# Experts' gates by way of DRAM and VectorE instead of TensorE, in the FFN stage of an attention and mixture-of-experts kernel

## The chip, the cores and the metric

The kernel runs on one core of one Trainium2 chip, in one launch. The metric is the device time in microseconds of one execution; three runs of the kernel before are shown. The engines are called PE (TensorE; PEld is its weight load), DVE (VectorE), ACT (ScalarE), POOL (GpSimd) and SP (SyncE, which here issues all DMAs). Each works through its own instructions in order and waits on semaphores that the others raise.

## The reference

Input x is 4 x 1024 tokens of 128 features, float32. The first half adds causal attention with 16 heads to x. The second half, which the change touches, adds a mixture-of-experts FFN to the result, for all 4096 tokens:

```
y    = layernorm(x)                                # no weights
enc  = sigmoid(y @ enc_W + enc_b)                  # 128 -> 256
cont = enc @ s2c_W + s2c_b                         # 256 -> 64
p    = softmax(tanh(cont @ rW1 + rb1) @ rW2 + rb2) # 8 experts
gates = the two largest of p over their sum, 0 elsewhere
h_e  = relu(cont @ We1[e] + be1[e])                # 64 -> 128, every expert
o_e  = h_e @ We2[e] + be2[e]                       # 128 -> 64
out  = sum over e of gates[e] * o_e
moe  = sigmoid(out @ c2s_W + c2s_b)                # 64 -> 256
dec  = sigmoid(moe @ dec_W + dec_b)                # 256 -> 128
x    = x + (layernorm(dec) * ln_g + ln_b)
```

## The kernel before

The attention works through 32 steps (4 batches of 8 pairs of heads). The FFN follows: `each_chunk` runs over 8 chunks (NC) of 512 tokens (CH), each of 4 tiles (TC) of 128; the first and the last chunk are written out, the six between run in a loop of two. Features lie on partitions and tokens along the free axis, except where a layer norm or the gates need tokens on partitions. The chunks are pipelined in software: in the body for chunk c each engine does the experts of chunk c, makes norm, encode, cont, router, logits and gates of chunk c+1 (the norm's turn even of c+2), and finishes chunk c-1 (c2s, decode, last layer norm, store). Nothing plans the order: it is the order of the calls in each engine's `chunk` function, and every handover is a semaphore count.

PE's chunk body, in order: two hidden layers, the first c2s of c-1, the gate turn, the encode of c+1, the second c2s, then gates, hidden layers and experts by pairs, with cont, decode, router, logits and the norm's turn between them.

- Gates: DVE computes them from the logits in `gates_1` (three small operations) and, after an exponential on ACT, in `gates_2` (twelve), with tokens on partitions. `pe_gate_turn` turns them; ACT's `gates_high` and DVE's `dve_gates_low` split them into two parts of reduced width; `pe_gates` then spreads each expert's row over 128 partitions by a matmul with the selection matrix SPREAD, which POOL builds once.
- Experts: `pe_hidden` puts an expert's hidden layer into one of two PSUM banks, ACT's `hidden` evacuates it with bias and relu, `dve_gate` multiplies it by the spread gates, and `pe_experts` adds two experts at a time into bank Z, even experts in partitions 0 to 63 and odd ones in 64 to 127. After the fourth pair it adds the gated bias, and ACT's `experts` copies Z to O.
- Finish of c-1: `pe_c2s` twice, ACT's `out_hidden`, `pe_decode`, DVE's `dve_decoded`, ACT's `decoded`, DVE's `dve_out_stats`, ACT's `out_deviation` (a square root, for which ACT loads another table), DVE's `dve_out_norm`, POOL's `finish` (three passes) and SP's `store`.

DVE's body has the gates of four experts first, then `dve_low` of c+1, `dve_decoded` of c-1, two more gates, `dve_out_stats` of c-1, and `gates_1` and `gates_2` of c+1 with the last two gates among their steps; `dve_out_norm` ends it. ACT's body ends with the eighth `hidden`, then:

```
if first:
    f_deviations(act, 1)
else:
    out_deviation(c - 1)
if not last:
    turn_of(c + 2)
experts(c)
```

`turn_of(k)` copies the turned norm of chunk k from PSUM to YT, which `pe_encode(k)` reads one chunk later.

Of the kernel before, what the change touches and what calls it, by code (L numbers as in the profile page):

```python
# [48 lines left out]
GSTEPS = 14  # L49
# [6 lines left out]
def build_program(nc, a, out):  # L56
    with ExitStack() as ctx:
# [9 lines left out]
        v_dram = nc.dram_tensor("v_scratch", (2, P, S), F32, kind="Internal").ap()  # L67
        rcp_dram = nc.dram_tensor("rcp_scratch", (2, 2, P // TR * TC, TR), F32, kind="Internal").ap()
# [85 lines left out]
        C2SB, BE2 = BV[:, 32:34], BV[:, 64:128]  # L154
        WE1 = WF[:, 0:S].rearrange("p (e h) -> p e h", e=E)
        RW1 = WF[:, S:S + P]
        BE2H, BE2L = WF[:, S + P:S + P + M], WF[:, S + P + M:S + 2 * P]
        SPREAD = KL[0][:, 0, :].rearrange("p (e m) -> p e m", e=E)
        GSTACK = KL[0][:, 1, P:P + CH]
# [14 lines left out]
        GP = tiled(PRS[:, 0:CH])  # L174
        small = lambda i, n=TC * E: PRS[:, CH + i:CH + i + n]
        twice = lambda x: x[:, :, 0:2 * LOW].rearrange("p t (r e) -> p t r e", r=2)[:, :, :, 0:E]
# [6 lines left out]
        H, GH, O, SMT = F[0:2], F[2:6], F[6], F[7:9]  # L183
# [15 lines left out]
        GB = [SP_[0][:, 0:CH], SP_[0][:, CH:S]]  # L199
        A0, A1 = SP_[1][:, 0:CH], SP_[1][:, CH:S]  # L200
# [36 lines left out]
        f_gates = sem("f_gates"); f_gt = sem("f_gt"); f_ghigh = sem("f_ghigh"); f_glow = sem("f_glow"); f_spread = sem("f_spread")  # L237
        f_h = sem("f_h"); f_g = sem("f_g"); f_relu = sem("f_relu"); f_gh = sem("f_gh"); f_w2 = sem("f_w2"); f_o = sem("f_o")
# [97 lines left out]
        def _(sp):  # L336
# [55 lines left out]
            def load_ffn():  # L392
# [7 lines left out]
                for dst, src in [(WE1_RAW[r], a["We1"].rearrange("e m h -> m e h")) for r in (slice(0, M), slice(M, P))] + \  # L400
# [12 lines left out]
                         (BE1, a["be1"].rearrange("e h -> h e")), (BE2[0:E], a["be2"]),  # L413
                         (BE2[LOW:LOW + E], a["be2"])]:
# [10 lines left out]
            with sp.Fori(0, NC) as c:  # L425
                store(c)
            sp.wait_ge(stored, NC * DMA)
# [34 lines left out]
        def _(gp):  # L462
# [75 lines left out]
            def finish(c):  # L538

                gp.wait_ge(g_y, c + 1)  # L540
                gp.tensor_tensor(PRO, NRM, LNG.unsqueeze(1).broadcast_to([P, TC, D]), ALU.mult).then_inc(nrm_free, 1)
                gp.wait_ge(nrm_free, c + 2)
                gp.tensor_tensor(OUT, PRO, LNBB.unsqueeze(1).broadcast_to([P, TC, D]), ALU.add).then_inc(f_shifted, 1)
                gp.wait_ge(f_shifted, c + 1)
                gp.tensor_tensor(OUT, OUT, X[:, bass.ds(c * TC, TC), :], ALU.add).then_inc(f_out, 1)
                gp.wait_ge(stored, (c + 1) * DMA)
            gp.wait_ge(f_weights, 1)
            gp.tensor_tensor(SPREAD[0:2 * LOW], IDENT[0:2 * LOW, 0:E].unsqueeze(2).broadcast_to([2 * LOW, E, P]),
                             IDENT[0:2 * LOW, LOW:LOW + E].unsqueeze(2).broadcast_to([2 * LOW, E, P]), ALU.add).then_inc(f_spread, 1)
# [6 lines left out]
            gp.memset(PRO[:, 0, 0:1], 0.0).then_inc(nrm_free, 1)  # L556

            def chunk(c, par, first, last):
# [213 lines left out]
        def pe_gate_turn(pe, c):  # L772

            pe.wait_ge(f_gates, c + 1)
            wait(pe, f_gh, c * E - 1)
            for k in range(TC):
                last = pe.transpose(GB[0][:, k * P:(k + 1) * P], GP[:, k, :], IDENT[:, :])
            last.then_inc(f_gt, 1)


# [6 lines left out]
        def pe_gates(pe, c, e):  # L787

            if e == 0:
                pe.wait_ge(f_glow, c + 1)  # L790
            wait(pe, f_gh, c * E + e - 1)
            pe.matmul(GB[e % 2], SPREAD[0:2 * LOW, e, :], GSTACK[0:2 * LOW], start=True, stop=True).then_inc(f_g, 1)  # L792

        def pe_experts(pe, c, p):

            pe.wait_ge(f_gh, c * E + 2 * p + 2)
            if p == 0:
                wait(pe, f_o, c)
            for e in (2 * p, 2 * p + 1):
                last = pe.matmul(Z[(e % 2) * M:(e % 2 + 1) * M, :], W2[:, e, :], GH[e % 4], start=(p == 0), stop=(e == E - 1))  # L800
            if p == E // 2 - 1:
                for be2 in (BE2H, BE2L):
                    last = pe.matmul(Z[0:M, :], be2[0:2 * LOW], GSTACK[0:2 * LOW], start=False, stop=be2 is BE2L)
            last.then_inc(f_w2, 1)
# [17 lines left out]
        def _(pe):  # L822
# [18 lines left out]
            pe.wait_ge(f_weights, 7)  # L841
# [19 lines left out]

            def chunk(c, par, first, last):
                for e in (0, 1):
                    pe_hidden(pe, c, par, e)
                if not first:
                    pe_c2s(pe, c - 1, 0)
                pe_gate_turn(pe, c)
                if not last:
                    pe_encode(pe, c + 1)
                if first:  # L870
                    pe.wait_ge(f_spread, 1)
                    pe.wait_ge(out_copied, STEPS * 2)
                else:
                    pe_c2s(pe, c - 1, 1)
                for e in (0, 1):
                    pe_gates(pe, c, e)
                for e in (2, 3):
                    pe_hidden(pe, c, par, e)
                if not last:
                    pe_cont(pe, c + 1)  # L880
                for e in (2, 3):
                    pe_gates(pe, c, e)
                pe_experts(pe, c, 0)
                if not first:
                    pe_decode(pe, c - 1)
                for e in (4, 5):
                    pe_hidden(pe, c, par, e)
                if not last:
                    pe_router(pe, c + 1, 1 - par)
                for e in (4, 5):  # L890
                    pe_gates(pe, c, e)
                pe_experts(pe, c, 1)
                if not last:
                    pe_logits(pe, c + 1)
                for e in (6, 7):
                    pe_hidden(pe, c, par, e)
                for e in (6, 7):
                    pe_gates(pe, c, e)
                pe_experts(pe, c, 2)
                if not last:  # L900
                    pe_norm_turn(pe, c + 2)
# [34 lines left out]
        def dve_prepare(v, n):  # L936
# [4 lines left out]
            if n == 1:  # L941
                v.wait_ge(f_high, 4)
                v.tensor_tensor(RW1[M:P], RW1_RAW[M:P], HIGH1[M:P].bitcast(F32), ALU.subtract).then_inc(f_weights, 1)
                v.tensor_copy(BE2H[0:2 * LOW], BE2[0:2 * LOW]).then_inc(f_high, 1)
                v.wait_ge(f_high, 5)
                v.tensor_tensor(BE2L[0:2 * LOW], BE2[0:2 * LOW], BE2H[0:2 * LOW].bitcast(F32), ALU.subtract).then_inc(f_weights, 1)
# [67 lines left out]
        def dve_step(v, it, half, par, first, last):  # L1014
# [71 lines left out]
            if last:  # L1086
                v.memset(GP, 0.0).then_inc(zeroed, 1)
# [19 lines left out]
        def gates_2(v, c, beside):  # L1107
# [7 lines left out]
            def step(op, n):  # L1115
                op.then_inc(gate_step, 1)
                if n in beside:
# [14 lines left out]
            wait(v, f_gt, c)  # L1132
            v.tensor_tensor(twice(GP), G1.unsqueeze(2).broadcast_to([P, TC, 2, E]),
                            RG.unsqueeze(2).unsqueeze(3).broadcast_to([P, TC, 2, E]), ALU.mult).then_inc(f_gates, 1)

        def dve_gates_low(v, c):

            low = slice(LOW, 2 * LOW)
            v.wait_ge(f_ghigh, c + 1)
            v.tensor_tensor(GSTACK[low], GB[0][low], GSTACK[low].bitcast(F32), ALU.subtract).then_inc(f_glow, 1)  # L1140

# [5 lines left out]
        def dve_gate(v, c, e):  # L1147
# [364 lines left out]
```

## Time and profile before

| | us |
|---|---|
| median of three runs | 1194.63 |
| lowest, highest | 1191.52, 1194.76 |
| the profiled execution, its time | 1196.98 |
| its span, first to last instruction | 1195.3 |
| PE, DVE, ACT, POOL busy in the span | 1085.8, 916.5, 710.1, 629.1 |

The profile is that of one execution. Its time is the device's for the whole launch, its span is from the first to the last instruction that the profiler saw. Times of rows are microseconds from the start of the span unless marked ns. The FFN is the part from about 980 us on. A matmul in float32 appears as two instructions, and the duration of one reaches beyond the start of the next, as they are pipelined: what one costs in a row of them is read from start to start.

### The profile page before, as it was taken

What the parts mean: (1) busy time and instruction counts of PE and PEld (TensorE: products, weight loads), DVE (VectorE), ACT (ScalarE), POOL (GpSimd) and SP (SyncE); (2) the same over time, 40 slices, a digit from 0 to 9 for tenths busy, and PEclk for the clock granted to TensorE, in tenths of its full rate; (3) what the DMA queues carried; (4) which work ended last, traced back from release to release, by engine and by line L of the source; (5) the groups of instructions that cost most, each with busy time, mean ns of one, the idle gap of its engine ahead of it and who ended that gap; (6) DMA issues with size and microseconds to landing.
All of it is one profiled execution on the core that took longest, in us unless ns stands there. A gap on an engine that the chain in (4) does not pass through costs nothing.

```text
span 1195.3 us, 51556 instructions
## 1 busy us (share of the span) xinstructions
PE 1085.8 (91%) x19964; PEld 776.9 (65%) x19964; DVE 916.5 (77%) x2215; ACT 710.1 (59%) x1489; POOL 629.1 (53%) x634
## 2 busy tenths in 40 slices
PE   4799999999999999999999999999999557999995
PEld 2567777777777777677777777777776445445442
DVE  7878888888888888788888888888888573565653
ACT  4656666656666666566656665666666243576663
POOL 5866666565656665656555555555566121023232
PEclk8899999999999999999999999999999877999997
DMA  8667776666777767677777776677777530000000
GB/s 186 169 169 168 179 169 163 163 163 163 169 174 167 171 163 172 161 172 171 173 172 171 165 169 163 163 163 174 168 171 170 125 68 10 1 10 18 9 10 25
DMA packets 121358, 164.53 MB, mean 138 GB/s; under 512 B 44272, under 2 KB 55536, under 8 KB 121328
## 3 DMA queue, kind: packets, MB, share of 16 engines
q1 hardware_dynamic: 121328, 164.15, 58.1%
q8 instruction: 17, 0.28, 0.1%
q14 instruction: 13, 0.11, 0.0%
HBM read 109.28 MB, written 21.23 MB: 109 GB/s over the span
## 4 chain that ended last, share of the span: by engine, by line
PE 73%; DVE 10%; DMA 6%; issue 5%; ACT 3%; SPq 2%; POOL 1%; DVEq 0%; ACTq 0%; POOLq 0%
PE ZB L622 25%; PE SPS L605 13%; PE SPS L606 10%; DMA XTB<-xt_scratch 5%; DVE PTZ L914 5%; PE ZB L590 5%; PE ZB L595 5%; PE ZB L800 3%; PE ZB L630 2%; PE SPS L792 2%; DVE SSB L974 2%; SPq L415 1%; PE ZB L784 1%; PE ZB L818 1%; PE SPS L757 1%
## 5 line engine op out<-in xcount | busy, mean ns | idle before, releaser
L974 DVE CUSTOM_DVE_ANT_0 SSB<-SPS,MASK 128x640 f32<-128x640 f32 (+7 forms) x512 | 374.1, 747 | 149.5 <-PE SPS L606 126.5
L605 PE MATMUL SPS<-KHP,QS 128*128 (+2 forms) x768 | 330.0, 434 | 33.5 <-DVE NM L974 28.1
L1283 ACT ACTIVATE PRL<-SSB,NM 128x640 f32<-128x640 f32 (+3 forms) x256 | 252.7, 987 | 161.2 <-DVE NM L974 98.2
L622 PE MATMUL ZB<-PTZ,VR 32*64 32x256 f32 (+2 forms) x16384 | 329.5, 296 | 18.9 <-DVE PTZ L914 18.9
L622 PEld LDWEIGHTS ZB<-PTZ,VR 32*64 32x64 f32 x16384 | 265.2, 131 | 73.3 <-issue 58.7
L459 POOL TENSOR_TENSOR X<-X,OT 128x512 f32 (+1 forms) x64 | 82.0, 1281 | 355.2 <-ACT OT L1293 346.7
L606 PE MATMUL SPS<-KLP,QS 128*128 (+2 forms) x768 | 261.4, 349 | 0.0
L914 DVE STREAM_TRANSPOSE PTZ<-PRL 128x640 f32<-128x640 f32 (+3 forms) x256 | 255.1, 1025 | 0.0
L605 PEld LDWEIGHTS SPS<-KHP,QS 128*128 128x128 f32 x768 | 145.7, 190 | 123.2 <-issue 58.5
L1283 ACT ACTIVATE PRS<-SSB,NM 128x128 f32<-128x128 f32 (+3 forms) x256 | 142.2, 556 | 118.1 <-DVE NM L974 117.7
L442 POOL TENSOR_TENSOR QS<-RAW,QS 64x512 fp32r<-64x512 f32 x128 | 165.1, 1290 | 10.3
L606 PEld LDWEIGHTS SPS<-KLP,QS 128*128 128x128 f32 x768 | 146.4, 191 | 35.3 <-issue 22.3
L453 POOL TENSOR_TENSOR KLP<-RAW,KHP 64x512 fp32r<-64x512 f32 x126 | 161.5, 1282 | 10.1
L590 PE MATMUL ZB<-XTB,WQK 128*128 128x512 f32 x252 | 131.0, 614 | 11.0 <-DMA XTB<-xt_scratch 10.7
L914 DVE STREAM_TRANSPOSE PTZ<-PRS 128x128 f32<-128x128 f32 (+3 forms) x256 | 115.1, 488 | 0.0
L1262 ACT ACTIVATE RAW<-ZB,BQKS,QKSCALE 128x512 f32<-128x512 f32 x124 | 92.2, 772 | 5.5 <-PE ZB L590 5.1
L440 POOL CAST QS<-RAW 64x512 fp32r<-64x512 f32 x128 | 77.5, 606 | 24.2 <-ACT RAW L1262 7.8
L451 POOL CAST KHP<-RAW 64x512 fp32r<-64x512 f32 x126 | 77.9, 618 | 13.2 <-POOL X L459 11.3
L1288 ACT ACTIVATE V<-ZB 128x512 f32<-128x512 f32 x64 | 37.9, 592 | 69.5 <-PE ZB L595 69.4
L595 PEld LDWEIGHTS ZB<-WV,XTB 128*128 128x128 f32 x512 | 59.8, 191 | 16.1 <-issue 16.0
L1152 DVE TENSOR_TENSOR PTZ<-PTZ,SPS 128x512 f32<-128x512 f32 x64 | 41.5, 681 | 37.1 <-PE SPS L792 21.2
L1419 ACT ACTIVATE PTZ<-ZB,BV 128x512 f32<-128x512 f32 x64 | 41.5, 685 | 45.1 <-PE ZB L785 44.3
(171 smaller groups left out, 1085.6 us busy)
## 6 DMA issues: line engine op xcount, KB each, us to landing
VR<-v_scratch SPq DMA_DIRECT2D x256, 256.0 KB, 5.5
KHP<-KHP SPq DMA_DIRECT2D x64, 256.0 KB, 3.2
KLP<-KLP SPq DMA_DIRECT2D x64, 256.0 KB, 3.9
v_scratch<-V SPq DMA_DIRECT2D x32, 512.0 KB, 7.6
RSB<-rcp_scratch SPq DMA_DIRECT2D x64, 256.0 KB, 3.9
XTB<-xt_scratch SPq DMA_DIRECT2D x62, 256.0 KB, 3.2
WQK<-in_W_q SPq DMA_DIRECT2D x33, 64.0 KB
WQK<-in_W_k SPq DMA_DIRECT2D x33, 64.0 KB
```

Source lines behind the costliest of these rows:

```text
L442: gp.tensor_tensor(QS[DH:P, h, part], q, high.bitcast(F32), ALU.subtract).then_inc(q_split, 1)
L453: gp.tensor_tensor(KL[par][DH:P, h, part], k, high.bitcast(F32), ALU.subtract).then_inc(k_split, 1)
L459: gp.tensor_tensor(xs, xs, OT[:, :].rearrange("p (t d) -> p t d", d=D), ALU.add).then_inc(out_evac, 1)
L590: pe.matmul(bank, WQK[:, h, :], XTB[:, c * CH:(c + 1) * CH], start=True, stop=True).then_inc(qk_filled, 1)
L595: last = pe.matmul(bank[:, k * P:(k + 1) * P], XTB[:, t * P:(t + 1) * P], WV[:, bass.ds((it % HP) * 2, 2), :].rearrange("p h e -> p (h e)" ...
L605: pe.matmul(SP_[n % 2][:, c0:c0 + wc], q, kh[:, c0:c0 + wc], start=True, stop=False)
L606: last = pe.matmul(SP_[n % 2][:, c0:c0 + wc], q, kl[:, c0:c0 + wc], start=False, stop=True)
L622: last = pe.matmul(ZB[h * DH:(h + 1) * DH, i, kt * TR:QT * TR], VR[rows, j, kt, h * DH:(h + 1) * DH], turned_block(h, kt, j, rows), start= ...
L914: v.transpose(turned_of(n), exps_of(n)).then_inc(turned, 1)
L974: v.tensor_tensor_reduce(out=SSB[n % 2][:, 0:w], in0=SP_[n % 2][:, 0:w], in1=MASK[:, S - w:S], scale=1.0, scalar=BIG, op0=ALU.add, op1=ALU ...
L1262: act.activation(RAW[:, s, :], bank, ACT.Identity, bias=bias[:, h:h + 1], scale=QKSCALE[:, 0:1]).then_inc(qk_evac, 1)
L1283: act.activation(exps_of(n), SSB[n % 2][:, 0:w], ACT.Exp, bias=NM[:, col:col + 1], scale=-1.0, accum_out=L[:, col:col + 1]).then_inc(exp_d ...
```

## The change

The gates no longer go through PE. DVE writes them expert by expert into GE, turns them in blocks of 32 x 32 into GT (`v.transpose`), and SP stores GT in a DRAM scratch of 8 rows of 512 and reads it back spread over partitions, even experts for partitions 0 to 63 and odd ones for 64 to 127, into GATES, of which there are two. The second layer of a pair runs without gates, each pair in a bank of its own (Z, GB[0], GB[1], and Z again for the fourth). DVE's new `dve_gate` takes a pair at a time from PSUM, adds the bias and multiplies by the gates in one operation, into OG[p]. POOL's `sum_pairs` adds the four. POOL's `finish` waits for the earlier store before it writes OUT again, no longer at its end. The orders of PE, DVE and ACT in a chunk are new. The bias be2 is loaded as four columns, element by element, its two casts on DVE, the zeroing of GP and the building of SPREAD go. The core of the diff, in the order SP, POOL, PE, DVE, ACT:

```diff
+            def spread_gates(c, par):
...
+                sp.wait_ge(f_gt, c + 1)
+                sp.nop(nofuse=True)
+                sp.dma_start(gate_dram[par].rearrange("e (t i c) -> i (e t) c", t=TC, c=TR), GT).then_inc(f_written, DMA)
+                sp.wait_ge(f_written, c * DMA + DMA)
+                sp.nop(nofuse=True)
+                for h in range(2):
+                    sp.dma_start(GATES[par][h * M:(h + 1) * M],
+                                 gate_dram[par].rearrange("(p h) n -> h p n", h=2)[h].partition_broadcast(M)).then_inc(f_spread, DMA)
+            sp.wait_ge(pv_done, STEPS * QT)
+            spread_gates(0, 0)
...
+            def chunk(c, par, first, last):
+                if not last:
+                    if not first:
+                        sp.wait_ge(f_og, c * 4)
+                        sp.nop(nofuse=True)
+                    spread_gates(c + 1, 1 - par)
+                if not first:
+                    store(c - 1)
...
+            def sum_pairs(c):
...
+                for i in (1, 2):
+                    gp.wait_ge(f_og, c * 4 + i + 1)
+                    wait(gp, f_pairs, c * 2 + i - 1)
+                    gp.nop(nofuse=True)
+                    gp.tensor_tensor(OG[0], OG[0], OG[i], ALU.add).then_inc(f_pairs, 1)
+                gp.wait_ge(f_og, c * 4 + 4)
+                gp.wait_ge(f_pairs, c * 2 + 2)
+                gp.nop(nofuse=True)
+                gp.tensor_tensor(O, OG[0], OG[3], ALU.add).then_inc(f_o, 1)
...
                 if first:
                     gp.wait_ge(f_rs, 2)
-                else:
+                sum_pairs(c)
+                if not first:
                     finish(c - 1)
...
         def pe_experts(pe, c, p):
...
+            pe.wait_ge(f_relu, c * E + 2 * p + 2)
+            wait(pe, f_og, c * 4 + (0, -2, -1, 1)[p])
+            for h in range(2):
+                last = pe.matmul(WB[p][h * M:(h + 1) * M, :], W2[:, 2 * p + h, :], H[(2 * p + h) % 4], start=True, stop=True)
             last.then_inc(f_w2, 1)
...
+            pe.wait_ge(out_copied, STEPS * 2)
+
             def chunk(c, par, first, last):
...
+                pe_hidden(pe, c, par, 0)
+                pe_hidden(pe, c, par, 1)
+                if not last:
+                    pe_encode(pe, c + 1)
+                pe_hidden(pe, c, par, 2)
+                pe_experts(pe, c, 0)
+                pe_hidden(pe, c, par, 3)
                 if not first:
                     pe_c2s(pe, c - 1, 0)
...
+                pe_hidden(pe, c, par, 4)
+                if not last:
+                    pe_cont(pe, c + 1)
+                if not first:
+                    pe_c2s(pe, c - 1, 1)
...
+                pe_experts(pe, c, 1)
+                pe_hidden(pe, c, par, 5)
+                if not last:
+                    pe_router(pe, c + 1, 1 - par)
+                pe_hidden(pe, c, par, 6)
                 if not first:
                     pe_decode(pe, c - 1)
...
                 if not last:
                     pe_logits(pe, c + 1)
...
                 pe_experts(pe, c, 2)
+                pe_hidden(pe, c, par, 7)
                 if not last:
                     pe_norm_turn(pe, c + 2)
                 pe_experts(pe, c, 3)
...
+            step(v.tensor_tensor(GE.rearrange("p (e t) -> p t e", t=TC), G1, over(RG), ALU.mult), 12)
+            wait(v, f_written, c * DMA)
+            v.transpose(GT, GE).then_inc(f_gt, 1)
...
+        def dve_gate(v, c, par, p):
+
+            v.wait_ge(f_w2, c * 4 + p + 1)
+            if p == 0:
+                v.wait_ge(f_spread, c * (2 * DMA) + 2 * DMA)
+                wait(v, f_o, c)
+            v.nop(nofuse=True)
+            v.scalar_tensor_tensor(OG[p], WB[p], BE2[:, p:p + 1], GATES[par][:, p, :], ALU.add, ALU.mult).then_inc(f_og, 1)
...
             def chunk(c, par, first, last):
...
                 if first:
                     v.wait_ge(out_evac, STEPS * 2 + 1)
                     f_norm_stats(v, range(NT - QT, NT))
...
+                    f_norm_scale(v, 1)
+                if not last:
+                    dve_low(v, c + 1, 1 - par)
+                dve_gate(v, c, par, 0)
+                dve_gate(v, c, par, 1)
+                if not first:
+                    dve_decoded(v, c - 1)
+                if not last:
+                    gates_1(v, c + 1)
+                dve_gate(v, c, par, 2)
+                if not last:
+                    gates_2(v, c + 1, {})
+                if not first:
                     dve_out_stats(v, c - 1)
...
+                dve_gate(v, c, par, 3)
+                if not first:
                     dve_out_norm(v, c - 1)
...
                 hidden(c, 0)
                 hidden(c, 1)
...
+                if first:
+                    f_deviations(act, 1)
                 if not last:
                     encoded(c + 1)
...
                 hidden(c, 7)
-                if first:
-                    f_deviations(act, 1)
-                else:
+                if not first:
                     out_deviation(c - 1)
                 if not last:
                     turn_of(c + 2)
-                experts(c)
```

## Rows read from the trace of the kernel before

**Rows 1.** The page's chain that ended last, shares of the span by engine.
```profile
PE 73%; DVE 10%; DMA 6%; issue 5%; ACT 3%; SPq 2%; POOL 1%; DVEq 0%; ACTq 0%; POOLq 0%
```

**Rows 2.** Windows: stretch, length, busy by engine (instructions), granted clock, DMA.
```profile
80.65:86.00 5.35, 3.80 (x30) 3.67 (x31) 4.43 (x7) 3.27 (x6) 0.41 (x1) 1.00 0.45 121
1007.10:1016.75 9.65, 9.65 (x17) 4.88 (x18) 1.97 (x3) 3.34 (x5) 0.00 (x0) 0.51 0.00 0
1076.79:1098.24 21.45, 21.38 (x89) 10.90 (x89) 13.58 (x39) 14.39 (x24) 6.11 (x6) 1.00 0.04 12
1159.72:1161.31 1.59, 0.00 (x0) 0.00 (x1) 0.27 (x2) 1.58 (x3) 1.24 (x1) 1.00 0.00 0
1163.37:1170.05 6.68, 6.68 (x19) 3.58 (x20) 2.29 (x4) 1.37 (x2) 0.77 (x1) 0.50 0.13 39
```

**Rows 3.** Timeline of a steady chunk, PE: start, duration, instructions merged.
```profile
1081.95 2.05 PE L818 MATMUL ZB<-XW,PTZ 128*128 128x128 f32 x16
...
1083.76 0.48 PE L784 MATMUL ZB<-KHP,WF 128*128 128x512 f32 x1
...
1085.33 0.73 PE L792 MATMUL SPS<-KLP 64*128 64x512 f32 x2
...
1085.99 1.08 PE L800 MATMUL ZB<-PTZ,XW 128*64 128x512 f32 x4
...
1086.99 1.06 PE L769 MATMUL SPS<-BV,V 128*128 128x8 f32 x8
...
1093.91 1.02 PE L812 MATMUL ZB<-PTZ,XW 128*128 128x512 f32 x2
...
1094.77 0.60 PE L777 MATMUL SPS<-IDENT,PRS 128*128 128x128 f32 x4
...
1095.21 1.88 PE L751 MATMUL SPS<-RAW,WV 128*128 128x512 f32 x4
```

**Rows 4.** The page's groups: busy, mean ns of one, idle before.
```profile
L1152 DVE TENSOR_TENSOR PTZ<-PTZ,SPS 128x512 f32<-128x512 f32 x64 | 41.5, 681 | 37.1 <-PE SPS L792 21.2
```

**Rows 5.** Timeline of the same chunk, DVE.
```profile
1087.22 0.86 DVE L1161 BATCH_NORM_STATS2 ST<-PTZ 128x6 f32<-128x128 f32 x4
...
1088.00 0.37 DVE L1165 BATCH_NORM_AGGREGATE MV<-ST 128x2 f32<-128x6 f32 x4
...
1091.01 0.18 DVE L1123 TENSOR_TENSOR PRS<-PRS 128x32 f32<-128x32 f32 x1
...
1094.18 0.23 DVE L1133 TENSOR_TENSOR PRS<-PRS 128x64 f32<-128x64 f32 x1
```

**Rows 6.** Timeline of chunk 0: first gates on DVE beside POOL.
```profile
1001.00 1.26 POOL L459 TENSOR_TENSOR X<-X,OT 128x512 f32<-128x512 f32 x1 [0.77 <-ACT OT L1293]
1001.07 0.18 DVE L1121 TENSOR_REDUCE PRS<-PRS 128x4 f32<-128x32 f32 x1 [3.54 <-ACT PRS L1410]
...
1001.50 0.81 DVE L1123 TENSOR_TENSOR PRS<-PRS 128x32 f32<-128x32 f32 x1
```

**Rows 7.** Timeline of the way into the FFN: a square root on ACT.
```profile
967.40 1.28 ACT L1275 ACT_TABLE_LOAD   x1
...
967.96 0.30 DVE L963 BATCH_NORM_AGGREGATE BV<-BV 128x2 f32<-128x6 f32 x3
...
968.70 0.32 ACT L1275 ACTIVATE BV<-BV,EPST 128x24 f32<-128x24 f32 x1
```

**Rows 8.** The chain that ended last, pieces in order: start, duration, what.
```profile
931.43 1.79 DMA rcp_scratch<-RT
...
953.15 1.92 DMA BV<-in_be
...
973.76 1.78 DVE WF L944
...
1178.42 0.61 ACT PTZ L1423
```

**Rows 9.** DMA issues from 978 to 992 us: count, size of one, us to landing.
```profile
RSB<-rcp_scratch SPq DMA_DIRECT2D x2, 256.0 KB, 3.9
```

More of the change, by code:

```diff
@@ L48 @@
 EPS = 1e-5
-GSTEPS = 14
+GSTEPS = 15
 DMA = 16
@@ L182, in build_program @@
         F = [PTZ[:, i * CH:(i + 1) * CH] for i in range(12)]
-        H, GH, O, SMT = F[0:2], F[2:6], F[6], F[7:9]
+        H, OG, SMT = F[0:4], F[4:8], F[8:10]
+        GE, GT = (PRS[:, 2 * CH + 512 + i * TC * E:2 * CH + 512 + (i + 1) * TC * E] for i in range(2))
+        GATES = [VR[:, i * 2:i * 2 + 2, :, :].rearrange("p a t c -> p (a t c)").rearrange("p (e n) -> p e n", n=CH) for i in range(2)]
         DT, DD = tiled(F[10]), tiled(F[11])
@@ L423, in store @@
                 sp.wait_ge(f_out, c + 1)
+                sp.nop(nofuse=True)
                 sp.dma_start(out_tiles[:, bass.ds(c * TC, TC), :], OUT).then_inc(stored, DMA)
-            with sp.Fori(0, NC) as c:
-                store(c)
-            sp.wait_ge(stored, NC * DMA)
+            def spread_gates(c, par):
[13 more added lines that the diff above has]
+                        sp.wait_ge(f_og, c * 4)
+                        sp.nop(nofuse=True)
+                    spread_gates(c + 1, 1 - par)
+                if not first:
+                    store(c - 1)
+            each_chunk(sp, chunk)
+            store(NC - 1)
+            sp.wait_ge(stored, NC * DMA + DMA)
         def split_q(gp, it, s):
@@ L770, in pe_logits @@
             last.then_inc(f_lg, 1)
[L772 to L778, printed above, removed]
         def pe_hidden(pe, c, par, e):
@@ L1209, in _ @@
             dve_biases(v)
-            v.wait_ge(zeroed, 3)
+            v.wait_ge(zeroed, 2)
             dve_low(v, 0, 0)
@@ L1218, in chunk @@
             def chunk(c, par, first, last):
-                dve_gates_low(v, c)
-                for e in range(4):
-                    dve_gate(v, c, e)
-                if not last:
-                    dve_low(v, c + 1, 1 - par)
-                if not first:
-                    dve_decoded(v, c - 1)
-                dve_gate(v, c, 4)
-                dve_gate(v, c, 5)
                 if first:
@@ L1451, in chunk @@
                 hidden(c, 1)
+                if first:
+                    f_deviations(act, 1)
+                if not last:
+                    encoded(c + 1)
+                hidden(c, 2)
+                hidden(c, 3)
                 if not first:
                     out_hidden(c - 1, 0)
-                gates_high(c)
+                hidden(c, 4)
                 if not last:
-                    encoded(c + 1)
+                    cont(c + 1, 1 - par)
                 if not first:
                     out_hidden(c - 1, 1)
-                hidden(c, 2)
-                hidden(c, 3)
+                hidden(c, 5)
                 if not last:
-                    cont(c + 1, 1 - par)
-                hidden(c, 4)
-                hidden(c, 5)
+                    routed(c + 1)
+                hidden(c, 6)
                 if not first:
@@ L1467, in chunk @@
                 if not last:
-                    routed(c + 1)
-                hidden(c, 6)
-                if not last:
                     exps(c + 1)
                 hidden(c, 7)
-                if first:
-                    f_deviations(act, 1)
-                else:
+                if not first:
                     out_deviation(c - 1)
```

106 lines of the change are left out of this document (17 added, 89 removed).

## The prediction

> **What bounds the kernel now.** I read the chain that ended last first: PE holds 73% of it [rows 1]. The change touches only the FFN stage behind the attention, so I then cut that stage into stretches by the windows view. A steady chunk lasts 21.45 us, PE is busy for 21.38 of them, and the granted clock is 1.00 [rows 2]: the FFN is bound by PE at the higher level (2.4 GHz), and seven of eight chunks repeat that. The timeline of PE in one such chunk then gives what each step costs, start to start [rows 3]: decode 1.81, two hidden layers with the router 1.57 (six instructions of 0.26, so a hidden layer 0.52), the two gate spreads of a pair 0.66, an expert pair 1.00, logits 1.06 until their end, one c2s 0.86, the gate turn 0.44, an encode 1.88.
>
> **What the change removes.** Per chunk four gate-spread pairs, 4 x 0.66 = 2.64, the gate turn, 0.44, and the two bias matmuls, taken as a gate pair, 0.66: 3.7 us of PE work, so 21.45 becomes about 17.7. ACT loses two evacuations. DVE has four fused gates instead of eight products and a subtraction; the fused form (PSUM and SBUF in, 128x512) isn't in the trace and I take the product's 0.68 [rows 4] for it, between 0.5 and 1.3. If PE stayed the bound, each chunk would gain 3.7 us.
>
> **What the change moves.** That gain needs PE never to wait, and the new orders of DVE and ACT forbid it. On DVE the statistics of the decoded chunk (`dve_out_stats(c-1)`) stood before `gates_1`; now they stand behind the whole of `gates_2(c+1)`. On ACT `out_deviation(c-1)`, which waits for these statistics, still stands right before `turn_of(c+2)`, and ACT works in order. PE's `pe_encode(c+2)`, now third in the next chunk, waits for `turn_of(c+2)`. So there is a closed loop: logits of a chunk, its gates, statistics, square root, turn, encode, and round to the next logits. Its length, from the start of `pe_c2s(.., 0)` on:
> - PE to the end of the logits: c2s 0.86, hidden 0.52, cont 1.88 (four instructions, as the encode), c2s 0.86, expert pair 1.00, hidden-router-hidden 1.57, decode 1.81, logits 1.06 = 9.56 [rows 3].
> - DVE to gate 2: `gates_1` (0.65) lies under PE's third expert pair, which gate 2 awaits: 0.95; gate 2 itself 0.68 [rows 4].
> - `gates_2`: from PB to the last product 3.17 + 0.23 [rows 5], SUM and RSUM 0.43 [rows 6], the turn of 128x32 about 0.22 (an estimate, as the product of 128x64 takes 0.23): 4.05.
> - GpSimd's second addition starts when gate 2 ends, just ahead of PB. In chunk 0 PB took 0.81 beside such an addition instead of 0.18, and ended as the addition did [rows 5, 6]: +0.63, between 0 and the addition's 1.26.
> - Statistics 1.15, from the first start to the last end [rows 5]; square root 0.32. Its table load of 1.28 costs nothing: the like load at 967.40 ran before the aggregates that the root waits for ended at 968.26 [rows 7]. Were that cover gone, +1.28.
> - Turn copy 0.61, as the copy of the same tile [rows 8]; then PE's encode 1.88, hidden 0.52, pair 1.00, hidden 0.52 = 3.92.
>
> Sum 9.56 + 0.95 + 0.68 + 4.05 + 0.63 + 1.15 + 0.32 + 0.61 + 3.92 = 21.9 us. So the loop alone takes back the whole gain, and PE, with 17.7 us of work, stands still for about 4.2 us in each chunk in front of its encode.
>
> The Trainium skill (SBUF — State Buffer, "SBUF: two separate sides") says that a DVE operation with two SBUF inputs and a GpSimd operation exclude each other for a whole instruction. By that rule PB waits out the rest of the addition, some 0.85 instead of 0.63: 6 x 0.2 = 1.3 us more in the sum. The row of chunk 0 speaks for it.
>
> **The clock.** A pause of 1.59 us before 1161.31 was followed, at 1163.37, by 6.68 us at 0.50, the lower level (1.2 GHz), with PE busy throughout; after the wait for the first gates the stage restarted at 1007.10 and ran 9.65 us at 0.51 [rows 2]. At half speed these stretches lost 3.3 and 4.8 us of PE work, mean 4.1. The new pause is 4.2 us, in every chunk, and what follows it (encode to c2s, cont, c2s) is PE's part of the loop: all of the loss lands in the period. 21.9 + 4.1 = 26.0 us, with 23.9 to 26.7 for 4.0 to 9.6 us at the lower level.
>
> **What lies beside.** Gates through DRAM: the write about 2.4 (1.79 for a quarter of the bytes [rows 8], plus an issue of 0.6), the read of two halves of 512 KB 6.0 (two of 256 KB took 3.9 [rows 9], of which the 1.79 of a small transfer stay and 2.1 double); at most twice 3.9. Together 8.4 to 10.2 after the turn. Gate 0 of the next chunk uses them, and has time until `dve_decoded` there: the turn ends 15.9 into the period, the decode 8.5 into the next (34.5 in all), and two gates go ahead of it, 1.4: 17 us. Hidden, at no cost. SP queues its store behind the gates' DMAs, and only GpSimd's OUT waits for that store, a chunk later: nothing. GpSimd gains three additions of 1.26, 6.1 to 9.9 us per chunk, below the period; only the third stands between gate 3 and c2s, and it ends before the encode does: nothing, or 1.3 if the encode were not late.
>
> **Head and tail.** On DVE the casts of the bias (1.78 [rows 8] and a subtraction of about 0.2), which end the chain into the FFN, fall away: -2.0; the two bias loads go element by element, between 0 and +1.9 (the last load now lands in 1.92 [rows 8]); I take +0.6. In chunk 0 PE no longer waits for gates, but ACT's `f_deviations(1)` now stands before `encoded(1)` and waits for statistics that DVE makes behind the first gates. These end near 1005; eight tiles of statistics take 2.3 (twice 1.15), the root and the table load back 1.6, two encoded and one hidden evacuation 2: PE, stopped after four hidden layers, restarts near 1011 instead of 1007, again at the lower level, but with more of its chunk behind it. I take +2.4, between 0 and 6. Head: +1. At the end the last chunk has no encode (-2.5 with the lower clock). Its gates are there early, so that from c2s of chunk 6 to O it needs c2s, hidden, c2s behind a tanh, pair, two hidden, decode, pair, gate, statistics, gate and an addition, 13 us partly at the lower level, where the trace has 20.7 (from 1158.3, three periods behind the c2s at 1093.91 [rows 3], to the end of the copy into O at 1179.0 [rows 8]); behind O nothing changes. Tail: -7.7 - 2.5 = -10.2.
>
> **Sum.** Six periods between the c2s of chunks 1 and 7: 6 x (26.0 - 21.45) = +27.3; with +1.0 and -10.2: +18.1 us on the profiled execution, which had a span of 1195.3 and a time of 1196.98. The median of the runs shown, 1194.63, is 0.2% below that; added to it, about 1212 us, slower by 1.5%. Own range of this case: 1197 to 1221.
>
> **Rivals.**
> - Faster: the clock stays up. Place: the encode. For it: in attention PE stood for 1.55 of 5.35 us and the clock stayed at 1.00 [rows 2]. The loop itself is then 21.9: 6 x 0.45 = +2.7, head +1, tail -10.6 (11.3 to O instead of 20.7, and 1.2 for the encode): -6.9, 1188 us. It decides from the point where a chunk loses under 1.1 us, 2.2 us at the lower level. Against it: a 4.2 us pause is over twice the one that was followed by a fall [rows 2]. The Trainium skill (TensorE: Matmul & The Clock Gate, "What's actually happening") puts the start at the lower clock at under 1% of a kernel's span; by that estimate the clock would add at most 12 us, and the result lie between 1188 and 1200. The same page's "HAM oscillation — how this bites in real kernels" tells of a kernel that pays it anew in each tile; the second restart in rows 2 agrees with that.
> - Much faster: PE stays the bound, since the square root or the statistics come earlier than I read. 6 x (17.7 - 21.45) = -22.5, head -2, tail -11: 1159 us. For it: PE's 21.38 of 21.45. Against it: the order in the code.
> - Slower by another way: the gates land late. It decides from 17 us after the turn, against at most 10.2; each us beyond costs up to 6. At 20 us: 1230.
>
> **Chances.** Forecast 0.64, clock stays 0.18 (a little of it within 0.3%), PE-bound 0.08, late gates or another stall 0.05, cases that cancel 0.05. Differences within 0.3% can't be told from none here. Faster 0.27, same 0.06, slower 0.67. The range leaves out the PE-bound case and the extremes: 1184 to 1222.
>
> **What would show it.** In steady chunks: PE idle for 4 us before the encode's first matmul, released by ACT's turn copy; ACT idle before the square root, released by DVE's aggregates; PEclk near 0.50 for 7 us of each chunk; a period near 26. PB slowed to some 0.8 in every chunk. Gates landed long before gate 0 starts. Wrong if the period is near 17.7, if PE's wait before the encode is under 1.5 us, or if gate 0 waits for the DMA.

## The result, and the profile after

The changed kernel took 1204.67 us, the median of 6 runs (1202.59 to 1211.9), against 1194.7 for the kernel before: a ratio of 1.0100, 95% interval 1.0073 to 1.0127. (Ratios here and below are estimates from the single runs of both kernels; that of the two medians is 1.0083.) It is slower by about 1.0%, where 1.5% was forecast (1212 us). The profiled execution took 1204.91 us with a span of 1203.2.

The chain that ended last, shares by engine, answers to [rows 1]:

```profile
PE 70%; DVE 15%; issue 5%; DMA 5%; ACT 2%; SPq 2%; POOL 1%; DVEq 1%; POOLq 0%; ACTq 0%
```

PE's share fell by 3 points and DVE's rose by 5: in the FFN, part of the chain now runs through DVE. Windows of the changed kernel, columns as in [rows 2]: a steady chunk from one first c2s to the next, five such periods in one stretch, one pause of PE, the part of another pause that ran at the lower level, and three stretches of PE work behind a pause:

```profile
1077.56:1101.30 23.74, 19.11 (x76) 9.93 (x75) 12.68 (x35) 13.76 (x21) 9.06 (x9) 0.93 0.21 52
1028.39:1149.29 120.90, 97.70 (x371) 50.48 (x371) 63.56 (x175) 68.80 (x105) 47.51 (x40) 0.89 0.26 61
1091.51:1095.72 4.21, 0.00 (x0) 0.00 (x1) 3.84 (x19) 0.91 (x3) 0.00 (x0) 1.00 0.02 4
1117.05:1119.47 2.42, 0.00 (x1) 0.01 (x1) 2.25 (x13) 0.91 (x3) 0.00 (x0) 0.50 0.04 7
1119.47:1123.85 4.38, 4.38 (x6) 1.83 (x6) 2.12 (x4) 3.57 (x5) 3.22 (x3) 0.50 0.66 140
1096.50:1099.55 3.05, 3.05 (x7) 1.04 (x5) 1.36 (x4) 2.91 (x4) 1.90 (x3) 0.51 0.57 163
1046.56:1052.20 5.64, 5.64 (x10) 2.14 (x10) 2.13 (x4) 4.38 (x6) 4.27 (x4) 0.50 0.72 168
```

In the second row the period is 120.90 / 5 = 24.18 us and PE is busy for 97.70 / 5 = 19.54 of it; before it was 21.38 of 21.45 [rows 2]. (The expectations below start from a mean of 24.35 us; the trace gives 24.18 for these five and 23.9 with the sixth.) In the third row PE does nothing for 4.21 us while DVE is busy for 3.84. The timeline of that pause, all engines, shows what DVE does there and answers to [rows 5 to 8]; in brackets is the idle time before an instruction and what ended it:

```profile
1088.89 1.27 POOL L587 TENSOR_TENSOR PTZ<-PTZ 128x512 f32<-128x512 f32 x1 [3.28 <-DVE PTZ L1149]
1089.00 1.20 DVE L1124 TENSOR_TENSOR PRS<-PRS 128x32 f32<-128x32 f32 x1
1089.20 1.28 ACT L1421 ACT_TABLE_LOAD   x1
...
1093.53 0.21 DVE L1135 STREAM_TRANSPOSE PRS<-PRS 128x32 f32<-128x32 f32 x1
1093.66 0.83 DVE L1158 BATCH_NORM_STATS2 ST<-PTZ 128x6 f32<-128x128 f32 x4
...
1094.41 0.37 DVE L1162 BATCH_NORM_AGGREGATE MV<-ST 128x2 f32<-128x6 f32 x4
...
1094.81 0.30 ACT L1421 ACTIVATE SD<-MV,EPS 128x4 f32<-128x4 f32 x1 [4.33 <-DVE MV L1162]
1095.02 0.58 ACT L1383 ACTIVATE RAW<-SPS 128x512 f32<-128x512 f32 x1
...
1095.72 0.69 PE L787 MATMUL SPS<-RAW,WV 128*128 128x512 f32 x1 [4.22 <-ACT RAW L1383]
```

Read from the bottom: PE's encode waits 4.22 us for ACT's copy of the turn, ACT stands 4.33 us before the square root that is queued ahead of that copy, and the root waits for the aggregates, which DVE makes only behind the whole second half of the gates. The waits of the FFN give the same over the stage; the columns are us in total, times, longest:

```profile
ACT SD L1421 <- DVE MV L1162: 26.0, 6, 4.3
PE SPS L787 <- ACT RAW L1383: 21.1, 5, 4.2
DVE PTZ L1149 <- DMA VR<-gate_scratch: 8.1, 2, 5.9
```

The groups of the FFN stage answer to [rows 4] (columns as there). The fused gate took 0.75 us where the product took 0.68; L1124 is the product that stood at 0.18 in [rows 5]:

```profile
L1149 DVE SCALAR_TENSOR_TENSOR PTZ<-ZB,BV,VR 128x512 f32<-128x512 f32 x16 | 11.9, 746 | 8.8 <-DMA VR<-gate_scratch 8.1 <-PE ZB L819 0.7
L1124 DVE TENSOR_TENSOR PRS<-PRS 128x32 f32<-128x32 f32 x8 | 9.2, 1148 | 0.3
```

The page's list of DMA issues (KB of one, median us to landing) has the gates' way back, for which [rows 9] stood in:

```profile
VR<-gate_scratch SPq DMA_DIRECT2D x16, 512.0 KB, 6.5
```

### The profile page after: what moved, and what is told of

It reads as the page before. It is cut to its first block, busy times and chain, and to the rows that moved or that the text cites. A ratio compares the mean times of both kernels' runs of the same rounds, so it can differ in the third digit from the quotient of the medians.

```text
span 1203.2 us, 51334 instructions
## 1 busy us (share of the span) xinstructions
PE 1068.1 (89%) x19852; PEld 767.9 (64%) x19852; DVE 907.8 (75%) x2180; ACT 705.2 (59%) x1474; POOL 656.6 (55%) x658
## 4 chain that ended last, share of the span: by engine, by line
PE 70%; DVE 15%; issue 5%; DMA 5%; ACT 2%; SPq 2%; POOL 1%; DVEq 1%; POOLq 0%; ACTq 0%
PE ZB L658 25%; PE SPS L641 13%; PE SPS L642 10%; DVE PTZ L920 6%; PE ZB L626 5%; PE ZB L631 4%; DMA XTB<-xt_scratch 4%; DVE SSB L977 3%; PE ZB L666 2%; PE SPS L787 2%; SPq L416 1%; PE SPS L793 1%; PE SPS L819 1%; PE ZB L834 1%; PE ZB L828 1%
## 5 line engine op out<-in xcount | busy, mean ns | idle before, releaser
L631 PE MATMUL ZB<-WV,XTB 128*128 (+1 forms) x512 | 66.7, 284 | 3.1 <-issue 2.1
L666 PE MATMUL ZB<-WO,PTZ 128*128 (+1 forms) x512 | 63.0, 277 | 0.8 <-DVE PTZ L934 0.8
```

What stands on the lines that cost most here:

```text
L631: last = pe.matmul(bank[:, k * P:(k + 1) * P], XTB[:, t * P:(t + 1) * P], WV[:, bass.ds((it % HP) * 2, 2), :].rearrange("p h e -> p (h e)" ...
L666: last = pe.matmul(bank[:, i * P:(i + 1) * P], ZN[g][:, i * P:(i + 1) * P], WO[:, bass.ds(it % HP, 1), :].rearrange("p o d -> p (o d)"), s ...
```

## The experiments

Nine traces exist beside the changed kernel's, and attention is the same code in all of them; still the first matmul of the FFN's chunk 0 came between 998.1 us (the changed kernel) and 1002.9 us (add_late). So below, "from the entry" is the time from that matmul to the end of the span in the one profiled execution of a kernel: 196.4 us before, 205.1 us in the changed kernel. In the changed kernel and those made from it PE stands 1.2 to 1.9 us right ahead of that matmul, until ACT has copied the last output of the attention; set from the end of that copy the two figures are 194.4 and 205.2 us.

**Statistics first.** In the changed kernel, the statistics move on DVE ahead of the gates' second half:

```diff
                 dve_gate(v, c, par, 2)
-                if not last:
-                    gates_2(v, c + 1, {})
                 if not first:
                     dve_out_stats(v, c - 1)
+                if not last:
+                    gates_2(v, c + 1, {})
                 dve_gate(v, c, par, 3)
```

> The changed kernel with one call moved on DVE: the statistics of the decoded chunk come right behind gate 2, ahead of the second part of the gates, instead of behind it. Theory (the closed loop through statistics, square root and turn copy sets the period, 24.35 us on the mean of six): the square root starts some 5 us earlier, PE no longer waits for the turn copy before its encode, and what comes last next is the fourth gate, which the first expert pair of the next chunk awaits: period 18.5 to 19.5, a pause of some 1.5 us per chunk, the clock mostly at the higher level; 1204.7 - 6 x 5.4 = 1172 us, between 1165 and 1180. Rival 1 (PE's own matmuls bound the period, the clock alone makes it long): under 5 us of change. Rival 2 (the way through DRAM bounds the period): no change, since the gates leave DVE no earlier.

Measured: 1178.67 us, ratio 0.9866 (0.9814 to 0.9918), 176.1 us from the entry. Windows of one steady chunk and of four:

```profile
1069.35:1088.10 18.75, 17.63 (x76) 9.24 (x75) 12.14 (x36) 13.58 (x21) 10.12 (x8) 1.00 0.29 71
1050.60:1125.57 74.97, 70.92 (x297) 36.77 (x297) 48.78 (x141) 54.35 (x84) 40.49 (x32) 1.00 0.30 71
```

PE's work per chunk is 17.63 us at the higher level (17.7 in the prediction), the period 18.75, and the clock stays at 1.00. The timeline of that chunk:

```profile
1080.54 0.86 DVE L1158 BATCH_NORM_STATS2 ST<-PTZ 128x6 f32<-128x128 f32 x4
...
1082.00 0.19 DVE L1124 TENSOR_TENSOR PRS<-PRS 128x32 f32<-128x32 f32 x1
...
1082.65 0.58 ACT L1383 ACTIVATE RAW<-SPS 128x512 f32<-128x512 f32 x1
...
1083.37 1.98 PE L787 MATMUL SPS<-RAW,WV 128*128 128x512 f32 x4
```

The turn is copied before PE needs it, and L1124 is back at 0.19, as GpSimd's addition now passes beside the statistics, which took 0.86 beside it (0.86 without it in [rows 5], 0.83 in the changed kernel). The position of the statistics is the cause of the pause.

**The same order in the kernel before.** Only the statistics move, behind the second half of the gates:

```diff
-                else:
-                    dve_out_stats(v, c - 1)
...
                 else:
+                    dve_out_stats(v, c - 1)
                     dve_out_norm(v, c - 1)
```

> The kernel before, with one call moved on DVE: the statistics of the decoded chunk behind the second part of the gates, as the change has it, and nothing else of the change. Theory: the same loop closes there. Gates end 1.2 us before the c2s of the next chunk in the trace of before; statistics 1.15, square root 0.32, turn copy 0.6 and the copy into O 0.6 now follow them, so each period gains about 3.2 us of pause, and the clock's loss of 2 on top: 6 x 3.2 to 6 x 5.5 more, 1214 to 1228 us. Rival (the order doesn't matter, the change's slowness comes from its new operations): 1194.7.

Measured: 1221.55 us, ratio 1.0227 (1.0164 to 1.029). Four periods and their waits:

```profile
1047.11:1151.36 104.25, 93.24 (x355) 47.09 (x353) 53.16 (x157) 57.83 (x93) 23.51 (x20) 0.92 0.04 10
```

```profile
ACT SD L1435 <- DVE MV L1165: 16.7, 4, 4.2
PE ZB L812 <- ACT PTZ L1422: 11.0, 4, 2.8
```

The period is 26.06 us. The pause shows up at another matmul, a c2s that waits for ACT's copy of Z into O (L1422), which is queued behind the same root and the turn copy, and the clock falls in each chunk. So order and content can be priced apart: with the old order the new content gains about 17 us (1195.97 to 1178.67), and the new order costs about 26 us with either content (1195.97 to 1221.55, 1178.67 to 1204.67).

**The turn ahead of the root on ACT.**

```diff
-                if not first:
-                    out_deviation(c - 1)
                 if not last:
                     turn_of(c + 2)
+                if not first:
+                    out_deviation(c - 1)
```

> The changed kernel with two calls swapped at the end of ACT's chunk: the turn copy ahead of the square root. Theory: the encode no longer waits, but the square root still waits for the statistics in ACT's queue, and the first hidden layer's evacuation of the next chunk stands behind it. PE then runs its encode (1.8 us) within the pause and stops before the third hidden layer instead: the period loses 0.5 to 1.5 of its 24.35, 1196 to 1202 us. Rival (only the turn copy's place matters): the pause goes, period near 20, 1178 us. Rival (the order on ACT doesn't matter): 1204.7.

Measured: 1198.3 us, ratio 1.0025 (0.9996 to 1.0053). Five periods and their waits:

```profile
1031.28:1144.16 112.88, 94.04 (x371) 48.68 (x370) 63.83 (x175) 67.49 (x105) 46.24 (x38) 0.94 0.27 62
```

```profile
ACT SD L1421 <- DVE MV L1162: 19.2, 5, 3.9
PE ZB L811 <- ACT PTZ L1408: 16.7, 7, 4.1
```

The wait for the turn is gone, and the next thing that ACT does takes its place: the evacuation of the first hidden layer, queued behind the root, without which PE can't start the third. Period 22.58. What blocks is the root's wait on an engine that works in order, not the turn itself.

**The pause filled.** Sixteen matmuls of 512 columns per chunk go into a bank that nobody reads, ahead of the encode:

```diff
                 pe_hidden(pe, c, par, 1)
+                if not first and not last:
+                    pe.wait_ge(f_og, c * 4 - 2)
+                    for _ in range(16):
+                        pe.matmul(GB[0], WE1[:, 0, :], CH_[par], start=True, stop=True)
                 if not last:
                     pe_encode(pe, c + 1)
```

> The changed kernel with 16 matmuls more per chunk (512 columns, result unused, 3.7 us at the higher level) in PE's queue between the second hidden layer and the encode, where PE stood still for 4.2 us. Theory (the clock costs some 2.3 us of each period, the loop itself is 21.9): the clock stays at the higher level in steady chunks, period 22.0, 1204.7 - 6 x 2.3 = 1191 us, between 1187 and 1196. Rival (the lower clock lies beside other waits and costs nothing): 1204 or more. Rival (the matmuls meet the lower level and double in length): slower by up to 6 x 3.2 us, 1224.

Measured: 1201.36 us, ratio 1.0062 (1.0038 to 1.0087), above the range that I gave; the interval overlaps the changed kernel's, so the reading rests on the trace. Five periods:

```profile
1035.41:1146.58 111.17, 106.20 (x451) 61.80 (x450) 63.50 (x175) 67.51 (x105) 43.96 (x37) 1.00 0.25 59
```

The clock holds at 1.00 and the period is 22.23 us: the loop without the clock's loss. The changed kernel's 24.18 less this is 1.95 us, and by another way, PE's busy time of 19.54 less the 17.63 that it needs at the higher level, it is 1.91. Both are half of the 4.1 that I had put in. PE's wait before the encode is down to 0.6 us and still ended by ACT's turn copy, so it is the loop that sets the 22.23. From the entry the kernel takes 199.7, 5.3 less than the changed one: 9.7 in the five periods, of which 2.5 go at the first c2s (32.8 from the entry instead of 30.3, as in chunk 1 PE has no pause to fill) and 1.9 behind the five, where no filler runs and the clock falls again.

**The second addition later.** GpSimd's second addition waits for the aggregates, and so no longer runs beside the product (L1124 in the changed kernel):

```diff
                     gp.wait_ge(f_og, c * 4 + i + 1)
+                    if i == 2 and not (isinstance(c, int) and c == 0):
+                        gp.wait_ge(g_aggr, c * TC)
```

> The changed kernel with one wait more: from chunk 1 on GpSimd's second addition waits for the statistics of the decoded chunk, so that DVE's product with the 1/sum (128x32), the first of the second half of the gates, has no addition beside it. Theory (the product waits out the rest of the addition, and sits in the closed loop): the product takes 0.19 instead of 1.20 us, each of the five steady periods is 1.0 shorter (24.2 to about 23.2), PE's pause before the encode 3.2 instead of 4.2; 1204.7 - 6 x 1.0 = 1198.7 us, 1196 to 1202. Rival (the loop is not what sets the period, or the additions run later than c2s needs them): the product gets short and the time stays at 1204 to 1206, PE waiting for the sum instead.

Measured: 1205.2 us, ratio 1.0078 (1.0049 to 1.0107): not told apart from the changed kernel. Windows of PE's work behind one pause and of the five periods, and the product and PE's wait (lines are 2 higher in this kernel):

```profile
1121.74:1127.50 5.76, 5.75 (x10) 2.14 (x10) 2.40 (x4) 4.39 (x6) 4.80 (x5) 0.50 0.73 168
...
1032.65:1152.38 119.73, 101.60 (x371) 51.40 (x371) 60.50 (x175) 68.79 (x105) 48.28 (x40) 0.86 0.27 62
```

```profile
1116.02 0.19 DVE L1126 TENSOR_TENSOR PRS<-PRS 128x32 f32<-128x32 f32 x1
...
1121.74 3.77 PE L789 MATMUL SPS<-RAW,WV 128*128 128x512 f32 x4 [3.22 <-ACT RAW L1385]
```

The mechanism came as the theory had it: product 0.19 instead of 1.20, pause 3.2 instead of 4.2. The time did not follow. The period is 23.95, only 0.23 shorter, because PE is now busy for 101.60 / 5 = 20.32 instead of 19.54 per chunk: 0.78 us more at the lower level. The clock fell here while PE still had about 1 us to wait, and the 5.76 us left of the low stretch lay on PE's work. The rival's cause (PE waiting for the sum) isn't in the trace; neither theory had the clock give the gain back.

**The gates read twice.** SyncE reads both halves again once they have landed, and gate 0 waits for the second reading:

```diff
-                for h in range(2):
...
+                for again in range(2):
+                    if again:
+                        sp.wait_ge(f_spread, c * (4 * DMA) + 2 * DMA)
+                        sp.nop(nofuse=True)
+                    for h in range(2):
+                        sp.dma_start(GATES[par][h * M:(h + 1) * M],
...
-                v.wait_ge(f_spread, c * (2 * DMA) + 2 * DMA)
+                v.wait_ge(f_spread, c * (4 * DMA) + 4 * DMA)
```

> The changed kernel, where SyncE reads both halves of the gates twice, the second time after the first has landed; gate 0 waits for the second. The landing comes about 6.6 us later, some 16 instead of 9.2 to 9.9 us after the turn of the gates. In the changed kernel gate 0 starts 12.7 after it, and could start 14.6 after it without moving the decoded sum. Theory (the way through DRAM lies beside the loop, with 3 to 5 us of room): the room is used up and 1 to 3 us per chunk come through, gate 0 waits for the DMA in every chunk, period 25 to 27; 1210 to 1222 us. Rival 1 (gates already set the period): all 6.6 come through in each chunk, about 1245. Rival 2 (more room than I read): 1204 to 1206.

Measured: 1235.96 us, ratio 1.0324 (1.0285 to 1.0363), between the theory's range and rival 1. Four steady periods and their waits:

```profile
1067.80:1171.89 104.09, 78.96 (x297) 40.72 (x296) 51.44 (x140) 54.40 (x84) 37.39 (x32) 0.90 0.39 90
```

```profile
DVE PTZ L1153 <- DMA VR<-gate_scratch: 17.2, 4, 5.6
PE SPS L791 <- ACT RAW L1387: 16.5, 4, 4.5
```

In the steady chunks the theory holds: the second reading landed 7.4 to 8.2 us behind the first (6.6 expected), and of that 26.02 - 24.18 = 1.8 come through, so the way through DRAM does lie beside the loop with room to spare. The total failed at the ends, where I had counted no more than in a steady chunk: from the entry to the first c2s it took 35.3 us (30.3 in the changed kernel), the first period 31.5 (24.8), and what follows the first c2s of chunk 6 37.2 (31.4). There is no room there, as the changed kernel's own wait of 5.9 before gate 0 of the last chunk shows.

**Statistics first, and gate 3 earlier.** On top of the statistics first, gate 3 moves on DVE into the second half of the gates:

```diff
-                    gates_2(v, c + 1, {})
-                dve_gate(v, c, par, 3)
+                    gates_2(v, c + 1, {5: lambda: dve_gate(v, c, par, 3)})
+                else:
+                    dve_gate(v, c, par, 3)
```

> The kernel with the statistics first on DVE, and there gate 3 besides moved ahead into the second half of the gates, behind its fifth step. With the statistics first PE works 18.0 of 18.75 us per chunk and stands 0.7 for gate 3 before the fourth expert pair's slot. Theory (gate 3 is what PE waits for): PE is the bound, period 17.9 to 18.3, about 1175 us, 1171 to 1178. Rival (the gates' way through DRAM, already waited for 1.6 to 1.8 us by gate 0, ends 0.75 later and takes the place): no gain or a loss, 1178 to 1184.

Measured: 1189.36 us, ratio 0.9949 (0.9924 to 0.9973): the rival, and worse than it said. Four chunks, two neighbouring ones of them, and the wait before gate 0 in the four:

```profile
1051.51:1131.91 80.40, 73.97 (x297) 38.86 (x296) 49.82 (x141) 55.07 (x85) 40.05 (x32) 0.96 0.29 66
1091.82:1110.49 18.67, 17.85 (x75) 9.23 (x74) 11.06 (x32) 13.54 (x21) 9.90 (x8) 1.00 0.32 71
1070.62:1091.82 21.20, 19.10 (x76) 10.17 (x75) 13.62 (x41) 13.80 (x22) 10.12 (x8) 0.92 0.28 63
```

```profile
DVE PTZ L1149 <- DMA VR<-gate_scratch: 12.9, 4, 3.9
```

Gate 0 now waits 3.2 us for the DMA on average (1.7 with the statistics first alone), and in every other chunk the clock falls: 18.67 and 21.20 us by turns. So PE's wait for gate 3 (2.4 us in four chunks with the statistics first) is gone, but it was paid with a longer wait for the gates' way through DRAM.

**Chunk 0 freed.** On top of the statistics first, the second root of the input's deviations moves behind chunk 0's last hidden layer on ACT, with its reciprocal on DVE and GpSimd's wait for it as late:

```diff
                 hidden(c, 1)
-                if first:
-                    f_deviations(act, 1)
                 if not last:
                     encoded(c + 1)
...
-                if not first:
+                if first:
+                    f_deviations(act, 1)
+                else:
                     out_deviation(c - 1)
```

> The kernel with the statistics first on DVE, and there besides, in chunk 0, the second square root of the input's deviations behind the last hidden layer instead of ahead of the tanh of chunk 1, with the reciprocal on DVE and GpSimd's wait for it as late. In all kernels with the new order PE stands 6.87 us after the fourth hidden layer of chunk 0, and restarts at the lower clock. Theory (the root stands in the way): that pause is nearly gone; the first gates, read back about 17 us into that trace's 1000s where gate 0 came at 20.2, then set the pace, so that 2 to 4 us are won: 1175 us, 1172 to 1178. Rival (the gates' landing and DVE's chain hold chunk 0 as long): no change against the kernel with the statistics first, 1178 to 1181.

Measured: 1175.35 us, ratio 0.9829 (0.9795 to 0.9862), the lowest median of all, though its interval overlaps that of the statistics first alone (0.9814 to 0.9918); from the entry 172.1, against 176.1 there. PE in chunk 0:

```profile
1008.38 1.88 PE L793 MATMUL SPS<-RAW,WV 128*128 128x512 f32 x4
...
1021.33 1.98 PE L819 MATMUL ZB<-PTZ,XW 128*64 128x512 f32 x4 [4.31 <-ACT PTZ L1409]
...
1029.65 1.02 PE L828 MATMUL ZB<-PRS,XW 128*128 128x512 f32 x2
```

The pause of 6.87 is gone, but one of 4.31 follows it, and the clock falls behind that one: the first c2s comes 28.3 us after the entry instead of 29.8. So the root stood in the way, and most of its time was hidden by what waits next. The other 2.5 us of the gain lie in and behind the sixth period. 2.0 of them come behind the last c2s, where the mean granted clock was 0.70 and PE was busy for 5.58 us, against 0.50 and 7.56 us with the statistics first alone; that the root's place brought this about is not shown.

## Why the prediction was right, point by point

Set side by side on the profiled executions, both cut at the first c2s of chunk 0 and five periods later (before: 1029.55 and 1136.81; after: 1028.39 and 1149.29):

| | before | after | change | predicted |
|---|---|---|---|---|
| up to the first c2s | 1029.55 | 1028.39 | -1.16 | +1.0 |
| five periods | 107.26 | 120.90 | +13.64 | 5 x 4.55 = +22.75 |
| rest | 58.49 | 53.91 | -4.58 | 4.55 - 10.2 = -5.65 |
| span | 1195.3 | 1203.2 | +7.9 | +18.1 |

- **PE's work removed.** Right: 17.63 us per chunk are left, 17.7 were predicted.
- **The closed loop.** Right in its place and nearly in its length: 22.23 us with the clock held (21.9 predicted). PE's pause is 4.2, as predicted, before the encode, and the table load lies under the root's wait. Two terms were small: the product beside GpSimd's addition took 1.20 instead of the 0.81 taken from [rows 6], and the fused gate 0.75 instead of 0.68.
- **The product's collision.** The addition runs from 1088.89 to 1090.16, the product from 1089.00 to 1090.20. The product ends when the addition does, with 1.02 us lost where the prediction took 0.63. The Trainium skill (SBUF — State Buffer, "SBUF: two separate sides") has one of the two wait out the other's whole instruction; the trace agrees, with 1.02 us where the prediction put 0.85 by that page.
- **The clock: the term that was mis-sized.** It falls in each chunk, as predicted, but costs 1.9 to 1.95 us per chunk and not 4.1. I took half of 6.68 and of 9.65 us from [rows 2], two stretches in which PE was busy throughout. Here part of a low stretch runs out while PE still stands: 2.42 us at 0.50 before 1119.47, with nothing to slow down, and 4.38 behind it. Of the three stretches of work at the lower level shown above, 3.05, 4.38 and 5.64 us, half is 1.5 to 2.8. In five periods the clock came out 10.8 us under its term and the loop 1.7 over its own: -9.1 of the 10.2 us by which the sum was too high. The direction hung on this term: five periods lost 9.75 us by the clock, more than the 7.9 by which the span grew. The prediction had put the point where the sign turns at 1.1 us per chunk, so the term could be off by half and the direction still come out.
- **Rival: the clock stays up.** It did not happen, and the filled pause shows what it would have given: 1.95 us per chunk. One of its grounds was the estimate by the Trainium skill (TensorE: Matmul & The Clock Gate, "What's actually happening"), at most 12 us; six periods of 1.95 would make 11.7, near that size, although the fall comes anew in each chunk.
- **Rival: PE stays the bound.** It did not happen, for the reason given against it, the order in the code. With the order put back PE nearly is the bound: 17.63 of 18.75 us, and 1178.67 us.
- **Rival: the gates land late.** Not in the steady chunks: in chunks 2 to 6 they land 9.5 to 9.8 us after the turn (predicted 8.4 to 10.2). But the room was less than I read: gate 0 starts 12.7 us after the turn and could start 14.6 after it without moving the decoded sum, not 17 (DVE stands 1.9 us between gate 1 and that sum). That the last chunk's gates are there early was wrong: gate 0 waits 5.9 us there, and 2.2 in chunk 1. In the timeline of DVE the turn ends at 1093.74 (above), and the next gate 0 follows the low part of the router's input:

```profile
1105.83 0.69 DVE L1140 TENSOR_TENSOR KHP<-V,KHP 128x512 fp32r<-128x512 f32 x1 [7.96 <-ACT KHP L1395]
1106.44 0.74 DVE L1149 SCALAR_TENSOR_TENSOR PTZ<-ZB,BV,VR 128x512 f32<-128x512 f32 x1
```

- **Head.** Chunk 0 restarts at 1010.01 (about 1011 predicted), as the timeline of PE shows:

```profile
1010.01 0.79 PE L811 MATMUL ZB<-KHP,WF 128*128 128x512 f32 x1 [6.87 <-ACT PTZ L1408]
```

  From the entry to the first c2s it is 30.3 us against 30.7, but the two entries aren't alike. The wait for ACT's last copy of the attention now stands ahead of chunk 0, and PE stands there, which the prediction had not counted:

```profile
998.13 0.47 PE L811 MATMUL ZB<-KHP,WF 128*128 128x512 f32 x1 [1.92 <-ACT OT L1286]
```

  In the kernel before, that copy ends only behind the entry:

```profile
1000.32 0.60 ACT L1293 ACTIVATE OT<-ZB 128x512 f32<-128x512 f32 x1 [1.45 <-POOL X L459]
```

  From the end of the copy (997.99 now, 1000.92 before) to the first c2s it is 30.4 us against 28.6: +1.8, where the prediction had +2.4 for chunk 0. The kernel before and its variant with the statistics late run the same code up to that c2s and differ by 2.0 there, so the +1.8 isn't told from scatter. The part ahead of the copy, the casts and the bias loads, is smaller than the scatter of the entry among the traces (4.7 us) and stays open.
- **Tail.** Within 1.1 us of the prediction, if the sixth period is counted to it, but by two misses that offset. The first c2s of chunk 6 and of chunk 7:

```profile
1171.74 1.02 PE L828 MATMUL ZB<-PRS,XW 128*128 128x512 f32 x2
...
1185.61 2.07 PE L828 MATMUL ZB<-PRS,XW 128*128 128x512 f32 x2 [2.35 <-POOL PRS L591]
```

  The sixth period, which has no encode, is 22.45 us, 1.05 less than the 26.0 - 2.5 of the prediction. From 1171.74 to the end it is 31.4 us against 37.0 before, 5.6 less instead of 7.7. Of the 2.1 missing, 1.4 lie where "nothing changes" had been predicted: from the first c2s of chunk 7 to the end it is 17.6 us, 16.2 before.

## What to carry to other kernels

When a tuned stage loses work on its bound engine, follow the shortest closed loop through the other engines before counting the gain: here a block of 1.2 us placed 5 us later on an in-order DVE held an in-order ACT, and that held PE. A pause of the matrix engine is to be priced twice, by its length and by the clock behind it, and the second price isn't a constant: only what of the low stretch falls on work counts, so shortening a pause without ending it may win next to nothing. Before a new path is called hidden, its room has to be read at the first and the last chunk too.

## What the runs showed of the hardware

- Shortening PE's pause from 4.2 to 3.2 us raised PE's time at work by 0.78 us per chunk (19.54 to 20.32; mean granted clock 0.89 and 0.86), so that 0.23 of 1.0 us was left; one trace of each kernel shows it. In the kernel with the statistics first, waits of 0.4 and 0.7 us in each chunk left the clock at 1.00.
- DVE's statistics of 128x512 took 0.86 us beside a GpSimd addition and 0.83 to 0.86 without, where a product of two SBUF tiles of 128x32 took 1.20 beside one and 0.18 to 0.19 without.
- ACT loads its table for the root while the root itself waits: 1.28 us from 1089.20, the root at 1094.81.
- Attention, the same in all ten traces but for what the change touches, ended up to 4.7 us apart, half of the effect that was to be found.
